# ACT's order in a selective-scan kernel: row statistics of x on ACT's accumulator, one product B x moved from POOL to DVE, the output projection added a step later

### What does this kernel compute?

```python
def mamba(x):                       # x is already _layernorm(x); Bsz 8, L 512, DIM 256
    mu = jnp.mean(x, axis=-1, keepdims=True)
    var = jnp.var(x, axis=-1, keepdims=True)
    h = (x - mu) / jnp.sqrt(var + 1e-05) * norm_w + norm_b
    h = h @ in_proj_w.T                                  # 512 channels
    h = silu(causal_conv4(h, conv_w))
    proj = h @ x_proj_w.T                                # dt_in, B (16), C (16)
    dt = softplus(dt_in @ dt_proj_w.T + dt_proj_b)
    A = -exp(A_log)
    # for every t: state = exp(A dt) * state + B h ;  y = sum_n state * C + D h
    return silu(y) @ out_proj_w.T + shortcut
x = x + _layernorm(mamba(_layernorm(x)))
# then: x = x + _layernorm(shared_and_routed_experts(_layernorm(x)))
```

### Which lines change?

ACT takes over the sums of x's rows and of their squared differences from the mean, by passes of 256 elements whose output is thrown away and whose sum goes to the accumulator's destination; VectorE's `lead` stays in use for blocks 0 and 1 alone. The mean comes out negated and the variance as a sum, and `moments` is given other factors. Step 12's product goes from POOL to VectorE (18 and 14 in place of 17 and 15). VectorE adds the two halves of the output projection in steps 17 and 19 in place of 16 and 18. ACT's Silus come in step 9 in place of 10, `moments` of x in step 24 in place of 29, and smaller pieces change places.

```diff
@@ -37,7 +37,7 @@
     CH = C // H
     Q = H * N
     PN = N // 2
-    BY_POOL = [q % 2 == 0 and q not in (22,) for q in range(Q)]
+    BY_POOL = [q % 2 == 0 and q not in (12, 22) for q in range(Q)]
     PQ = sum(BY_POOL)
     DQ = Q - PQ
     NTH_P = [sum(BY_POOL[:q]) for q in range(Q + 1)]
@@ -121,6 +121,8 @@
         prow = [sb(f"prow{i}", [P, L], where=A) for i in range(2)]
         bst = [sb(f"bst{i}", [P, J, 6], where=A) for i in range(3)]
         mv0 = [sb(f"mv0_{i}", [P, J, 2], where=A) for i in range(2)]
+        xsum = sb("xsum", [P, J], where=A)
+        unused = sb("unused", [P, DIM], BF16, where=A)
         mv = [sb(f"mv{i}", [P, J, 2], where=A) for i in range(3)]
         lnv = [sb(f"lnv{i}", [P, J], where=A) for i in range(4)]
         rstd = [sb(f"rstd{i}", [P, J], where=A) for i in range(4)]
@@ -238,6 +240,8 @@
         vb = sem("vector_back_chain")
         sf = sem("scalar_chain")
         mv0_ready = sem("mv0_ready")
+        row_passes = sem("row_passes")
+        mean_ready = sem("mean_ready")
         mv_ready = [sem(f"mv_ready{i}") for i in range(3)]
         rs_ready = [sem(f"rs_ready{i}") for i in range(4)]
         h1_ready = sem("h1_ready")
@@ -612,9 +616,9 @@
             ln_exp_tables()
 
 
-            def moments(i, b, mvt, scale=1.0, eps=epsc):
+            def moments(i, b, mvt, scale=1.0, eps=epsc, sign=-1.0):
                 nc.scalar.activation(lnv[i][:], mvt[:, :, 1], ACT.Ln, bias=eps[:], scale=scale)
-                nc.scalar.activation(nmr[i][:], mvt[:, :, 0], ACT.Identity, scale=-1.0).then_inc(rs_ready[i], 1)
+                nc.scalar.activation(nmr[i][:], mvt[:, :, 0], ACT.Identity, scale=sign).then_inc(rs_ready[i], 1)
                 act.wait_ge(rs_ready[i], 3 * b + 1)
                 nc.scalar.activation(rstd[i][:], lnv[i][:], ACT.Exp, scale=-0.5).then_inc(rs_ready[i], 1)
                 act.wait_ge(rs_ready[i], 3 * b + 2)
@@ -633,9 +637,31 @@
                 return last
 
             def lead(f, par, q):
-                if q == 29:
+                def row_pass(k, func, bias, dst):
+                    if k == 0:
+                        act.wait_ge(mv0_ready, f)
+                    else:
+                        act.wait_ge(row_passes, (2 * J - 1) * (f - 2) + k)
+                    nc.scalar.activation(unused[:], xin[:, k % J, :], func, bias=bias,
+                                         accum_out=dst).then_inc(mv0_ready if k == 2 * J - 1 else row_passes, 1)
+
+                if q in (3, 4, 5, 6):
+                    j = q - 3
+                    if j == 0:
+                        act.wait_ge(x_loaded, 16 * (f + 1))
+                    row_pass(j, ACT.Identity, 0.0, xsum[:, j:j + 1])
+                if q == 7:
+                    act.wait_ge(row_passes, (2 * J - 1) * (f - 2) + J)
+                    nc.scalar.activation(mv0[par][:, :, 0], xsum[:], ACT.Identity,
+                                         scale=-1.0 / DIM).then_inc(mean_ready, 1)
+                    act.wait_ge(mean_ready, f - 1)
+                    row_pass(J, ACT.Square, mv0[par][:, 0, 0:1], mv0[par][:, 0, 1:2])
+                if q == 10:
+                    for j in range(1, J):
+                        row_pass(J + j, ACT.Square, mv0[par][:, j, 0:1], mv0[par][:, j, 1:2])
+                if q == 24:
                     act.wait_ge(mv0_ready, f + 1)
-                    moments(3, f, mv0[par], 1.0 + EPS, eps2c)
+                    moments(3, f, mv0[par], (1.0 + EPS) / DIM, eps2c, 1.0)
                 if q == 30:
                     if not (isinstance(f, int) and f == 0):
                         act.wait_ge(dt_ready, C * f)
@@ -653,7 +679,7 @@
                     act.wait_ge(inproj_ready, C * f + c + 1)
                     nc.scalar.activation(acc[:, c], psF[:], ACT.Identity,
                                          scale=cw[:, c, TAPS - 1:TAPS]).then_inc(tap_done, 1)
-                if q == 10:
+                if q == 9:
                     act.wait_ge(conv_done, C * (f + 1))
                     if not (isinstance(f, int) and f < 2):
                         act.wait_ge(y_kept, H * (f - 1))
@@ -696,7 +722,7 @@
             def back(b, q):
                 if q == 5:
                     act.wait_ge(mv_ready[0], b + 1)
-                    moments(0, b, mv[0])
+                    moments(0, b, mv[0], 1.0 / DIM, epsc, 1.0)
                 if q == 7:
                     act.wait_ge(xres_loaded, 16 * (b + 1))
                     if not (isinstance(b, int) and b == 0):
@@ -775,19 +801,26 @@
                         keep_y(i - 1, 1)
                     if do_scan and q == N + SUM_LAG - 1:
                         keep_y(i, 0)
+                    if do_back and q in (26, 27):
+                        back(i - 1, q)
                     if do_front:
                         front(i + 1, 1 - par, q)
-                    if do_back:
+                    if do_back and q not in (26, 27):
                         back(i - 1, q)
                     if not do_front:
                         early(q)
-                    if q == 10 and (do_front or do_back):
+                    if q == 9 and (do_front or do_back):
                         ln_exp_tables()
-                    if do_scan and q == 8:
+                    if do_scan and q == 6:
                         act.wait_ge(mv0_ready, i + 1)
-                        nc.scalar.activation(mv[0][:].rearrange("p j a -> p (j a)"),
-                                             mv0[par][:].rearrange("p j a -> p (j a)"),
-                                             ACT.Identity).then_inc(mv_ready[0], 1)
+                        if isinstance(i, int) and i < 2:
+                            nc.scalar.activation(mv[0][:, :, 0], mv0[par][:, :, 0], ACT.Identity, scale=-1.0)
+                            nc.scalar.activation(mv[0][:, :, 1], mv0[par][:, :, 1], ACT.Identity,
+                                                 scale=float(DIM)).then_inc(mv_ready[0], 1)
+                        else:
+                            nc.scalar.activation(mv[0][:].rearrange("p j a -> p (j a)"),
+                                                 mv0[par][:].rearrange("p j a -> p (j a)"),
+                                                 ACT.Identity).then_inc(mv_ready[0], 1)
                     if do_lead:
                         lead(i + 2, par, q)
 
@@ -926,10 +959,10 @@
                 act.dma_start(xg[g % 2][:].rearrange("p k t -> p (k t)"),
                               xnT_d[LATE_FROM + g]).then_inc(xg_loaded[g % 2], 16)
 
-            for q in range(10):
+            for q in range(9):
                 back(NB - 1, q)
             keep_y(NB - 1, 1)
-            back(NB - 1, 10)
+            back(NB - 1, 9)
             for c in range(FC):
                 sh_silu(0, c)
             load_group(2)
@@ -1040,13 +1073,13 @@
                                                    op0=ALU.add, op1=ALU.min).then_inc(min_done, 1)
 
             def back(b, q):
-                if q in (16, 18):
+                if q in (17, 19):
                     h = q // 2 - 8
                     dve.wait_ge(h0_ready, b + 1)
                     dve.wait_ge(oproj_ready, 2 * b + h + 1)
                     half = ao[:, 2 * h:2 * h + 2].rearrange("p a c -> p (a c)")
                     nc.vector.tensor_tensor(half, psF[:], half, ALU.add).then_inc(ao_done, 1)
-                if q == 18:
+                if q == 19:
                     dve.wait_ge(ao_done, 2 * b + 2)
                     stats(1, cb, b, ao, mv[1], mv_ready[1])
                 if q in (22, 24):
@@ -1102,12 +1135,10 @@
                         early_act(q - 12)
                     if do_back:
                         back(i - 1, q)
-                    if do_choose and q == 20:
+                    if do_choose and q == 21:
                         choose(i - 2)
                     if do_front:
                         front(i + 1, 1 - par, q)
-                    if do_lead:
-                        lead(i + 2, par, q)
 
             def first_front():
                 lead(0, 0, 10)
@@ -1168,9 +1199,9 @@
 
             sh_act(0, 0, 0)
             sh_act(0, 0, 1)
-            back(NB - 1, 16)
+            back(NB - 1, 17)
             sh_act(0, 0, 2)
-            back(NB - 1, 18)
+            back(NB - 1, 19)
             sh_act(0, 0, 3)
             choose(NB - 2)
             back(NB - 1, 22)
@@ -1559,7 +1590,7 @@
                         early(q)
                     if do_back and q not in (15, 17):
                         back(i - 1, q, do_front)
-                    if q == 19 and i >= 2:
+                    if q == 20 and i >= 2:
                         choose(i - 2)
 
             first_front()
```

### What does the profiler show before the change?

The page is one execution under the profiler, slowest core; times in us unless marked ns, Lnnn a source line. Parts: engine busy times, 40 slices in busy tenths (PEclk is TensorE's granted clock), DMA queues, the critical chain, the costliest instruction groups (busy, mean ns, idle before and its releaser), DMA issues.

```text
span 1409.9 us, 15087 instructions
## 1 busy us (share of the span) xinstructions
PE 1173.1 (83%) x4782; PEld 520.5 (37%) x4783; DVE 1090.0 (77%) x1449; ACT 770.8 (55%) x1275; POOL 1088.5 (77%) x565
## 2 busy tenths in 40 slices
PE   5667678786787887888679698788999999999996
PEld 2222223222331422322233242233556655566653
DVE  4598999999999999999998989799241115776675
ACT  5757468676876876867787686556431111111111
POOL 0589999999999999999999999999112824444553
PEclk9898899899999999989998999899999999999998
DMA  3921211240150122124024012300269522222220
GB/s 108 275 67 62 90 60 32 75 150 0 67 189 1 62 99 96 32 75 149 2 74 166 1 62 95 129 0 31 90 237 321 161 75 82 81 81 79 83 66 15
DMA packets 72066, 127.64 MB, mean 91 GB/s; under 512 B 8759, under 2 KB 48448, under 8 KB 67904
## 3 DMA queue, kind: packets, MB, share of 16 engines
q1 hardware_dynamic: 60432, 103.72, 22.2%
q0 software_dynamic: 7152, 16.81, 3.8%
q10 hardware_dynamic: 4416, 6.29, 1.4%
HBM read 97.79 MB, written 31.76 MB: 92 GB/s over the span
## 4 chain that ended last, share of the span: by engine, by line
PE 48%; DVE 21%; ACT 13%; POOL 11%; issue 6%; DMA 0%; DVEq 0%; POOLq 0%; ACTq 0%; SPq 0%
DVE state L1090 12%; PE psX L1647 10%; POOL state L511 6%; PE psX L1582 5%; PE psY L1529 5%; PE bank L1451 4%; PE bank L1486 3%; ACT psX L763 3%; PE psY L1595 3%; POOL bx L500 3%; DVE acc L1025 3%; DVE bx L1078 3%; PE bank L1664 2%; PE psY L1664 2%; POOL lt L516 2%
## 5 line engine op out<-in xcount | busy, mean ns | idle before, releaser
L511 POOL TENSOR_TENSOR state<-state,cbc 128x1024 f32<-128x1024 f32 x256 | 605.8, 2390 | 14.8 <-DVE state L1090 14.7
L1090 DVE TENSOR_TENSOR_SCAN state<-psX,bx 128x1024 f32<-128x1024 f32 x256 | 578.5, 2279 | 31.7 <-ACT psX L763 13.5
L763 ACT ACTIVATE psX<-dt,aneg 128x511 f32<-128x511 f32 x512 | 330.6, 679 | 193.5 <-DVE state L1090 192.8
L500 POOL TENSOR_TENSOR bx<-xh,bbc 128x1024 f32<-128x1024 f32 x120 | 290.3, 2420 | 59.2 <-DMA bbc<-bc_rows 43.3
L1529 PE MATMUL psY<-state,ident 64*64 64x512 f32 x2048 | 284.4, 649 | 18.3 <-POOL state L511 18.3
L1486 PE MATMUL bank<-prow,ident 128*128 128x512 f32 x272 | 170.6, 713 | 114.9 <-DVE bx L1078 114.9
L1078 DVE TENSOR_TENSOR bx<-xh,bank 128x1024 f32<-128x1024 f32 x136 | 162.8, 1197 | 9.3 <-PE bank L1486 9.1
L1529 PEld LDWEIGHTS psY<-state,ident 64*64 64x64 f32 x2048 | 63.9, 139 | 201.7 <-issue 128.8
L961 ACT ACTIVATE sg<-psX 128x512 f32<-128x512 f32 x39 | 23.3, 597 | 196.6 <-PE psX L1647 191.3
L1486 PEld LDWEIGHTS bank<-prow,ident 128*128 128x128 f32 x272 | 48.3, 210 | 205.9 <-DVE bx L1078 169.0
L581 POOL DMA_INDIRECT ysl<-shared_rows,idx x39 | 40.3, 1033 | 80.3 <-DVE idx L1258 75.6
(11 more groups left out here) (200 smaller groups left out, 1726.5 us busy)
## 6 DMA issues: line engine op xcount, KB each, us to landing
cbc<-bc_rows SPq DMA_DIRECT2D x32, 1024.0 KB, 4.7
bbc<-bc_rows SPq DMA_DIRECT2D x16, 1024.0 KB, 6.2
slot_in<-ao SPq DMA_DIRECT2D x1, 5011.5 KB, 35.1
xsl<-slot_in SPq DMA_DIRECT2D x39, 128.5 KB
xin<-in_x SPq DMA_DIRECT2D x8, 512.0 KB, 4.3
xr<-in_x SPq DMA_DIRECT2D x8, 512.0 KB, 5.5
x_rows<-ao SPq DMA_DIRECT2D x8, 512.0 KB, 2.9
xn_rows<-xr SPq DMA_DIRECT2D x8, 512.0 KB, 3.2
```

What stands on the lines that cost most here:

```text
L500: nc.gpsimd.tensor_tensor(bx[q % RB][:], xh[par][:, h * CH:(h + 1) * CH], bbc[:, n // 2].unsqueeze(1).broadcast_to([P, CH, L]), ALU.mult). ...
L511: nc.gpsimd.tensor_tensor(w[:], w[:], cbc[:, n].unsqueeze(1).broadcast_to([P, CH, L]), ALU.mult).then_inc(weighted, 1)
L763: e = nc.scalar.activation(decay[q % RD][:, c, 1:L], dt[par][:, h * CH + c, 1:L], ACT.Exp, scale=aneg[:, h * CH + c, n:n + 1])
L1090: nc.vector.tensor_tensor_scan(st[q % RS][:].rearrange("p c t -> p (c t)"), decay[q % RD].rearrange("p c t -> p (c t)"), bx[q % RB][:].rea ...
```

### What were the times without the change?

| what | before |
|---|---|
| median of 3 runs | 1410.12 us (1409.76 to 1411.52) |
| the profiled execution's own time | 1411.66 us |
| its span in the profile | 1409.9 us |
| busy: PE / DVE / ACT / POOL | 1173.1 / 1090.0 / 770.8 / 1088.5 us |
| largest shares of the chain that ended last | PE 48%, DVE 21%, ACT 13%, POOL 11% |

### What did the forecast say?

POOL was taken to set the pace inside the scan: 2.0 us less per block, 12 us over six full blocks plus perhaps 1.5 us each for first and last, so 1410.1 - 15 = 1395 us, range 1388 to 1405.

### What happened to the run time?

Change in run time: -0.28%.

The changed kernel takes 1407.05 us (8 runs, 1405.87 to 1408.51), the kernel before beside it 1410.83 us (8 runs, 1409.76 to 1413.51): a ratio of 0.9972, 95% interval 0.9963 to 0.9981. It is 3.8 us faster, where 15 us were forecast. Every time in this document is that of fast executions; one of 1971.3 us, with a mean granted clock of 0.65, is left out of the kernel it belongs to. The two profiled executions have spans of 1409.9 and 1404.6 us, so their traces account for 5.3 us.

A forecast was written before the change was run, and what follows sets the result against it.

The forecast's parts named there:

- POOL sets the pace inside the scan: Scan: POOL's 117.3 us of work per block bounds it; one product less leaves 114.9 us, 2.0 us less per block expected.
- The product costs VectorE 1.2 us, which fits under POOL's work: VectorE gains a 1.20 us product, loses x's row statistics; with waits it wants 113.5 to 115.5 us, close under POOL's 114.9.
- The projection added a step later removes most of 2.18 us: Step 16: VectorE's longest wait, 2.18 us for the output projection, should mostly go when the projection is added a step later.
- The count of blocks: Six full blocks give 12 us; the first and the last give perhaps 1.5 us each.
- ScalarE's three squares behind the Silus might make VectorE the pace-setter, about 1418 us: Step 10: ACT's squares hold back the next decays; DVE waits 5 us more per block, sets the pace at 119 us.

### Why was the prediction right in sign and wrong in size?

**The main cause.** Taking one product of a block from POOL (GpSimd) did not save the 2.0 us of the block that were forecast, 2.4 of POOL's time less 0.5 of new waiting. Moved to VectorE with nothing else changed, it made the kernel 10.6 us slower (1421.5 against 1411.0 us beside it) and a block 2.1 us longer (117.4 in the mean to 119.5). With the reorder, which is all the rest of the change, it lengthens the stretch that it touches by 1.8 us (38.9 to 40.7). What the kernel gained in a block it has from the reorder of ScalarE's and VectorE's work, worth 1.7 to 3.0 us where nothing holds the block up (117.4 in the mean to 114.4 and 115.7 us). The two nearly cancel: the six middle blocks gained 3.7 us in all, 0.6 each, and POOL's idle time in the changed kernel grew by 1.1 us a block (5.7 to 9.5 us from 300 to 700 us) where 0.5 was forecast.

In what follows a weighing is POOL's product of a state and C, a spread is the pair of matmuls with which TensorE copies a row of B over the partitions for a product on VectorE, dt's input is the eight matmuls from xh (the channels behind the first Silu) with which the next block's dt begins, and the minimum is VectorE's pass over lt in steps 23 and 24, which is held up where it takes far more than its usual 1.2 to 2.5 us. The table has, for the third to the sixth block of each trace, the time from the start of VectorE's scan of step 10 to the start of dt's input on TensorE and to that of POOL's weighing of step 20, and from there to the next block's scan of step 10. The block's period is the sum of the last two.

| kernel | to dt's input | to weighing 20 | on to next scan 10 | period |
|---|---|---|---|---|
| before | 7.1-7.4 | 40.5 | 75.6-77.4 | 116.1-117.9 |
| product moved alone | 10.5 | 42.4 | 77.0-77.2 | 119.5-119.6 |
| reorder alone, minimum not held | 7.4 | 38.8-38.9 | 75.4-76.8 | 114.4-115.7 |
| reorder alone, minimum held | 7.1-7.2 | 39.8-39.9 | 81.5-81.6 | 121.4 |
| both (the change) | 9.7-10.0 | 40.6-40.9 | 75.4-75.5 | 116.1-116.3 |
| the change, 1.1 us less POOL work in step 8 | 9.6-9.7 | 40.6 | 75.4 | 116.0-116.1 |
| the change, product 12 on VectorE cut to 8 of 512 elements a row | 9.7-10.0 | 40.7-41.0 | 75.4-75.5 | 116.1-116.4 |
| and the spread of B for it cut to 8 columns | 8.5-9.2 | 39.5-40.2 | 75.4-76.8 | 114.9-117.0 |

**"POOL sets the pace inside the scan": this step failed.** The forecast read it from POOL's busy time, 117.3 us of work in a block and 117.8 of 120 us in a window. The sum of 117.3 counts time twice, since the records of neighbours overlap; the window's figure does not, and still says only that POOL was seldom idle. POOL in the kernel before, in order of time:

```profile
420.25 4.67 POOL L511 TENSOR_TENSOR state<-state,cbc 128x1024 f32<-128x1024 f32 x2
424.88 2.34 POOL L500 TENSOR_TENSOR bx<-xh,bbc 128x1024 f32<-128x1024 f32 x1
427.19 4.66 POOL L511 TENSOR_TENSOR state<-state,cbc 128x1024 f32<-128x1024 f32 x2
```

From 420.25 to 427.19 us three instructions start, one each 2.31 us, and not each 2.39 or 2.42. 47 of them by their starts, the difference of 4.5 us and two instructions that VectorE's minimum stretches by 1.0 us each make 115.1 us of work, in blocks of 116.1 to 117.9.

More important is where POOL waits. The product of step 12 was made in POOL's step 8. From there to step 20 POOL follows VectorE's scans and ends in a wait for them, so that less work means a longer wait: half a weighing, 1.1 us, taken out of step 8 of the changed kernel left the block at 116.05 us (116.1 before that), and POOL's idle time between 300 and 700 us rose from 9.5 to 12.6 us. Taken out of step 26, behind that wait, it shortened the way on to the next block by 0.7 to 0.9 us in three of four blocks, and the kernel took 1404.2 us in place of 1407.05. The chain of waits of the changed kernel, in order of time (start, us, what), shows who leads:

```profile
447.23 1.12 DVE bx L1111
448.36 0.04 issue
448.40 2.08 PE bank L1517 x2
...
454.84 3.64 PE bank L1444 x8
...
462.56 3.71 PE bank L1450 x8
...
472.90 1.84 ACT lt L705
...
481.16 2.19 DVE state L1123
483.34 0.07 issue
483.41 2.36 POOL bx L504
```

In this half of the block it runs over VectorE, TensorE and ScalarE, the next block's convolution, dt's input, projection and softplus, and comes to POOL only at 483 us, in step 20.

**"The product costs VectorE 1.2 us, which fits under POOL's work": right of VectorE, but the price was elsewhere.** With the product cut to 8 of 512 elements a row the block stayed at 116.1 to 116.4 us. The price is in TensorE's queue. A product on VectorE needs a spread of B, and the spreads share one bank of PSUM, so the one for step 12 waits for VectorE's product of step 11, and the sums of step 7, the spread for step 13 and the sums of step 8 stand behind it, all ahead of dt's input. The reorder had made xh ready 2.4 us after the scan of step 10 begins, in place of 6.8; dt's input could use none of it and began at 9.7 us or later, where with the product on POOL it began at 7.1 to 7.4. The work ahead of it also meets TensorE at its lower clock. The window view of the changed kernel, by twos of microseconds (the number behind the five engines' busy times is the granted clock):

```profile
448.00:450.00 2.00, 1.60 (x2) 0.50 (x2) 1.97 (x2) 1.98 (x2) 2.00 (x1) 0.50 0.00 0
...
452.00:454.00 2.00, 2.00 (x10) 0.71 (x10) 2.00 (x1) 1.94 (x7) 2.00 (x2) 0.72 0.00 0
454.00:456.00 2.00, 2.00 (x11) 0.68 (x4) 1.97 (x3) 2.00 (x4) 2.00 (x2) 1.00 0.00 0
```

TensorE had idled for 5.7 us, and its granted clock is 0.50, the lower level of 1.2 GHz, until about 453 us. The Trainium skill, "TensorE: Matmul & The Clock Gate", section "What's actually happening", says that a gate halves the array's clock after it has been idle and restores it once it has been busy; the trace agrees, with 2.08 us against 1.12 for the same two matmuls. Cutting the spread for step 12 to 8 columns gave back 0.5 to 1.2 us of the 1.8 us that the move adds up to the weighing of step 20. What the rest is was not shown: two other orders of TensorE's queue (dt's input ahead of the spread for step 13, 1425.0 us; the sums of step 7 ahead of the spread for step 12, 1427.9 us) each moved the wait elsewhere. With dt's input ahead it began at 7.4 us again, and the stretch to the weighing of step 20 was still 41.4 to 42.3 us, as VectorE then waited for the spread.

**"The projection added a step later removes most of 2.18 us": right, without profit.** In the block looked at VectorE no longer waits there, but 3.2 us for spreads and decays just ahead of it, since the whole chain behind dt's input is late. What the later adding and the rest of the reorder save is seen with the product on POOL: 38.9 us to the weighing of step 20, in place of 40.5, and up to 1.6 us less behind it. Which piece of the reorder gives how much was not tested.

**The count of blocks.** Expected were 12 us in six middle blocks; they gave 3.7. Expected were 1.5 us each of the first and the last. The last lost 3.0 us, and the reorder alone already loses 2.5 there. The first gained 3.0 us, but by an event that nobody had priced: the minimum over lt took 8.25 us before the change and 1.34 after, which hides the cost of ScalarE's 7.7 us wait for x. With the row passes in the first block made three steps later that wait was gone, the first block was 2.4 us shorter and the kernel took 1404.6 us.

**"ScalarE's three squares behind the Silus might make VectorE the pace-setter, about 1418 us": this did not come.** The reorder alone, squares and all, has the shortest clean blocks, 114.4 us; whether the squares cost a part of what the rest of the reorder gained was not tested.

**Why the change is faster all the same.** With the product back on POOL the reorder is slower than the kernel before, 1420.2 us, although its clean blocks are the shortest: VectorE's minimum was held up in three of seven blocks, for 7.8 to 8.3 us, and the third to the sixth block take 118.2 us in the mean. In the changed kernel all 14 minima take 1.2 to 2.4 us. So the sign was luck: it did not come by the time saved on POOL, and each of the two parts alone is slower than the kernel before.

The traces show where two of the three held minima begin. The reorder put the copy of the logits a step later, where VectorE waits for TensorE. The reorder with the product on POOL, and then the changed kernel, in order of time:

```profile
369.19 1.57 PE L1517 MATMUL bank<-prow,ident 128*128 128x512 f32 x2 [2.26 <-DVE bx L1111]
370.69 1.99 PE L1560 MATMUL psY<-state,ident 64*64 64x512 f32 x8
...
374.84 0.19 DVE L1105 COPY logits<-bank 128x32 f32<-128x32 f32 x1 [2.27 <-PE bank L1507]
```

```profile
484.50 1.12 PE L1517 MATMUL bank<-prow,ident 128*128 128x512 f32 x2 [2.26 <-DVE bx L1111]
485.55 1.09 PE L1560 MATMUL psY<-state,ident 64*64 64x512 f32 x8
...
488.56 0.19 DVE L1105 COPY logits<-bank 128x32 f32<-128x32 f32 x1 [0.68 <-PE bank L1507]
```

TensorE idles 2.26 us ahead of both, and then come a spread, the sums of a state and the logits. In the first its granted clock is 0.50 from 370 to 372 us, in the second 1.00 from 484 to 488 us. In the nine traces with the reorder, blocks three to seven, 32 of 45 such copies wait 0.68 us, and the first minimum behind each takes 1.20 us. In the other 13 TensorE's sums ahead of the logits take 1.55 to 1.99 us in place of 1.09 and the copy waits 2.2 to 3.5 us; the first minimum takes 1.8 to 7.8 us in 11 of them, and, wherever it is the third to the sixth block, the way on to the next is 76.8 us or more. The kernel before and the one with the product alone moved have no such wait, and the changed kernel only in its last block. Why the clock fell in some blocks and not in others, why the minimum then lost 0.6 us in one block and 6.6 in another, and what held the first block's minimum, where no logits are copied, stays open, as no run was made for it.

### What carries over to other kernels?

A busy share of 98% does not make an engine the pace-setter: check its work by starts and not by the sum of recorded durations, and look at which stretch of the loop it ends in a wait. Work taken from it ahead of such a wait only lengthens the wait. When an operation changes engines, price also what it makes other engines do in their queues (here a broadcast on TensorE in front of the critical matmuls), and try the parts of a change alone, since here each of the two parts by itself made the kernel slower.

### What did the runs show of the hardware that was not expected?

- A VectorE instruction with both inputs in SBUF, next to POOL instructions that run back to back, took 7.80 us where 1.2 to 2.5 are usual, and ended 1.08 us after three POOL instructions in a row. At other times VectorE goes first, and POOL's instruction takes 3.3 us and not 2.3. The Trainium skill, "SBUF — State Buffer", section "Who interferes with whom", says that such a pair contends for a shared read port and that whichever comes second is blocked while the other has it; the stretch to 3.3 us agrees, and the 7.8 us show that VectorE can lose it to a whole row of instructions and not to one.
- TensorE's half clock after an idle time of 4.8 to 5.7 us is paid by what comes next, also when that is less work: a spread of 8 columns in front left the next one at 1.99 us. Doing the sums earlier, in what would have been idle time, led to a second idle time of 1.36 us, and dt's input began about 0.9 us later than without. Behind one and the same idle time of 2.25 or 2.26 us ahead of the logits, TensorE's matmuls ran at least in part at half clock in 13 of 45 blocks and at full clock in 32.
- A pass on ScalarE over 256 elements into the accumulator takes 0.41 us (sum) or 0.50 us (square) and a read of the accumulator of 0.19 us, where 0.59 us was reckoned for the pass.
